# Last attention: split queries and keys stacked in 96 rows through a DRAM scratch

### Which function is being tuned?

```python
# x: (32, 100, 256), kv = ctx: (32, 361, 256), 16 heads of 16
xn  = rmsnorm(x, gq)
kvn = rmsnorm(kv, gkv)
q = (xn @ wq.T).reshape(B, S, NUM_HEADS, HEAD_DIM)
k = (kvn @ wk.T).reshape(B, K, NUM_HEADS, HEAD_DIM)
v = (kvn @ wv.T).reshape(B, K, NUM_HEADS, HEAD_DIM)
scores = jnp.einsum('bshd,bkhd->bhsk', q, k) * HEAD_DIM ** (-0.5)
attn = jax.nn.softmax(scores, axis=-1)
o = jnp.einsum('bhsk,bkhd->bshd', attn, v).reshape(B, S, D_MODEL)
out = xn + (o @ wo.T + bo)
```

### Which lines change?

In the last attention the weights are no longer doubled. The projection of eight heads' queries and of their keys each fill 128 rows once. Their high and low halves are evacuated whole (`qhi`, `qlo`, `khi`, `klo`) and written row by row to scratches in DRAM, and are read back as stacks of 96 rows: two heads of 16 dimensions, each as three groups. For keys the groups are high, low, high, and for queries high, high, low; queries of the two heads stand in separate columns, and the rows of the other head are zero, from a scratch that is cleared once. One score pass then gives high x high, high x low and low x high. The key projection is one product group in place of two, the splits come after the move of even heads on VectorE, and the scores of the next unit wait for the loads of the stacks.

```diff
@@ -89,6 +89,9 @@
 A_FULL = 4
+R3 = 96
+QPITCH = 1000
+QGROUP = 16 * QPITCH - T
...
@@ -124,8 +127,8 @@
     Layer(3, 16, C, WIDE,
-          {(0, 0): "QK", (1, 1): "K", (2, 0): "V", (4, 1): "T", (5, 1): "W"},
-          {"Q": [0], "K": [1, 2], "V": [0, 2], "T": [2], "W": [2]}, {"split": 4}),
+          {(0, 0): "QK", (2, 0): "V", (4, 1): "T", (5, 1): "W"},
+          {"Q": [0], "K": [1], "V": [0], "T": [2], "W": [2]}, {"split": 4}),
 ]
...
@@ -192,10 +195,10 @@
     if n == 3:
-        Kst = [sb(f"kstack{p}", [P, 2, CE], F32R) for p in range(2)]
-        khi = sb("k_hi", [P, 2, C], F32R)
-        Qh = [sb(f"q_hi{p}", [P, UH, T], F32R) for p in range(2)]
-        Ql = [sb(f"q_lo{p}", [P, UH, T], F32R) for p in range(2)]
+        Kst = [sb(f"kstack{p}", [R3, 4, CE], F32R) for p in range(2)]
+        Qst = [sb(f"qstack{p}", [R3, 4, 2, T], F32R) for p in range(2)]
+        khi, klo = sb("k_hi", [P, CE], F32R), sb("k_lo", [P, CE], F32R)
+        qhi, qlo = sb("q_hi", [P, T], F32R), sb("q_lo", [P, T], F32R)
     if n >= 2:
...
@@ -319,10 +325,9 @@
                 if n == 3:
-                    for t in range(2):
-                        for kk in range(KT):
-                            mm = pe.matmul(out[:, t * T:(t + 1) * T], W["wq"][:, kk, (2 * npar + t) * P:(2 * npar + t + 1) * P],
-                                           xT[:, kk, :], start=(kk == 0), stop=(kk == KT - 1))
+                    for kk in range(KT):
+                        mm = pe.matmul(out[:, 0:T], W["wq"][:, kk, npar * P:(npar + 1) * P], xT[:, kk, :],
+                                       start=(kk == 0), stop=(kk == KT - 1))
                 else:
...
@@ -351,7 +356,7 @@
                         pe.wait_ge(split_lo, nbatch + 1)
-                    c0 = (npar if n == 2 else 2 * npar + i) * P
+                    c0 = npar * P
                     for kk in range(KT):
...
@@ -426,11 +431,9 @@
                 if i == 0:
-                    pe.wait_ge(done["Q"].sem, done["Q"].at(u - 1))
-                if i % 4 == 0:
-                    pe.wait_ge(done["K"].sem, done["K"].at(u - 1, i // 4))
-                pe.matmul(out, Qh[par][:, i, :], Kst[par][:, i // 4, :], start=True, stop=False)
-                mm = pe.matmul(out, Ql[par][:, i, :], Kst[par][:, i // 4, :], start=False, stop=True)
+                    pe.wait_ge(q_in.sem, q_in.at(u - 1))
+                    pe.wait_ge(k_in.sem, k_in.at(u - 1))
+                mm = pe.matmul(out, Qst[par][:, i // 2, i % 2, :], Kst[par][:, i // 2, :], start=True, stop=True)
             mm.then_inc(ac_mm.sem, 1)
...
@@ -596,16 +599,14 @@
-                dve.wait_ge(khi3.sem, khi3.at(u, i))
-                dve.scalar_tensor_tensor(Kst[npar][:, i, 0:C], khi[:, i, :].bitcast(F32), W["neg"][:, 0:1], src[:, 0:C],
-                                         ALU.mult, ALU.add).then_inc(done["K"].sem, 1)
+                dve.wait_ge(khi3.sem, khi3.at(u))
+                dve.wait_ge(k_out.sem, k_out.at(u - 1))
+                dve.tensor_tensor(klo[:, 0:C], src[:, 0:C], khi[:, 0:C].bitcast(F32), ALU.subtract).then_inc(done["K"].sem, 1)
             if k == "Q" and n == 3:
                 dve.wait_ge(qhi3.sem, qhi3.at(u))
-                for a in range(4):
-                    rr = slice(32 * a, 32 * a + 32)
-                    ins = dve.scalar_tensor_tensor(Ql[npar][rr, a:UH:4, :], src[rr, 0:2 * T].rearrange("p (t q) -> p t q", t=2), 0.25,
-                                                   Qh[npar][rr, a:UH:4, :].bitcast(F32), ALU.mult, ALU.subtract)
-                ins.then_inc(done["Q"].sem, 1)
+                dve.wait_ge(q_out.sem, q_out.at(u - 1))
+                dve.scalar_tensor_tensor(qlo[:, :], src[:, 0:T], 0.25, qhi[:, :].bitcast(F32),
+                                         ALU.mult, ALU.subtract).then_inc(done["Q"].sem, 1)
             if k in "QK" and n in (1, 2):
...
@@ -712,7 +714,7 @@
                 k = order[m][0]
-                late = n == 0 and k == "K"
+                late = n == 0 and k == "K" or n == 3 and k in "QK"
                 if runs(AUX_WINDOW[k], u) and late == (m not in uses[i, part]):
...
@@ -779,19 +781,17 @@
             if k == "K" and n == 3:
-                act.wait_ge(aux_mm["K"].sem, aux_mm["K"].at(u, i))
-
-                act.wait_ge(done["K"].sem, done["K"].at(u - 1, i))
-                if i == 0:
-                    act.wait_ge(ac_mm.sem, ac_mm.at(u - 1))
-                act.copy(khi[:, i, :], src[:, 0:C]).then_inc(khi3.sem, 1)
+                act.wait_ge(aux_mm["K"].sem, aux_mm["K"].at(u))
+
+                act.wait_ge(done["K"].sem, done["K"].at(u - 1))
+                act.wait_ge(k_out.sem, k_out.at(u - 1))
+                act.copy(khi[:, 0:C], src[:, 0:C]).then_inc(khi3.sem, 1)
             if k == "Q" and n == 3:
                 act.wait_ge(aux_mm["Q"].sem, aux_mm["Q"].at(u))
-                act.wait_ge(ac_mm.sem, ac_mm.at(u - 1))
-                for a in range(4):
-                    rr = slice(32 * a, 32 * a + 32)
-                    ins = act.activation(Qh[npar][rr, a:UH:4, :], src[rr, 0:2 * T].rearrange("p (t q) -> p t q", t=2), ACT.Copy, scale=0.25)
-                ins.then_inc(qhi3.sem, 1)
+
+                act.wait_ge(done["Q"].sem, done["Q"].at(u - 1))
+                act.wait_ge(q_out.sem, q_out.at(u - 1))
+                act.activation(qhi[:, :], src[:, 0:T], ACT.Copy, scale=0.25).then_inc(qhi3.sem, 1)
             if k in "QK" and n in (1, 2):
...
@@ -1016,6 +1016,9 @@
                     sp.dma_start(rsb[:, :], rs_src(0, P)).then_inc(rsb_in, 16)
+                if n == 3:
+                    sp.dma_start(io["qscr"], Kst[1][:, :, :].bitcast(F32).rearrange("p m c -> p (m c)")[:, 0:QPITCH]).then_inc(cleared_rows, 16)
+                    sp.wait_ge(cleared_rows, 16)
             if isinstance(u, int) and u == 1 and io["ahead"]:
...
@@ -1058,6 +1061,33 @@
                     sp.dma_start(rsb[:, :], rs_next).then_inc(rsb_in, 16)
+            if n == 3 and runs(W_N, u):
+
+                def spread_rows(dst, pitch, step, width, s, full):
+                    at = bass.AP(tensor=dst.tensor, offset=dst.offset + s, ap=[[step, 4], [pitch, 32], [1, width]])
+                    return sp.dma_start(at, full[:, 0:width].bitcast(F32))
+
+                sp.wait_ge(q_in.sem, q_in.at(u - 1))
+                sp.sem_inc(sp_gate, 1)
+                sp.wait_ge(qhi3.sem, qhi3.at(u))
+                for s in (0, 1):
+                    spread_rows(io["qscr"], QPITCH, 2 * T, T, 2 * s * QGROUP, qhi).then_inc(q_out.sem, 16)
+                sp.wait_ge(done["Q"].sem, done["Q"].at(u))
+                spread_rows(io["qscr"], QPITCH, 2 * T, T, 4 * QGROUP, qlo).then_inc(q_out.sem, 16)
+                sp.wait_ge(k_in.sem, k_in.at(u - 1))
+                sp.sem_inc(sp_gate, 1)
+                sp.wait_ge(khi3.sem, khi3.at(u))
+                for s in (0, 2):
+                    spread_rows(io["kscr"], 4 * CE, CE, CE, 32 * s * 4 * CE, khi).then_inc(k_out.sem, 16)
+                sp.wait_ge(done["K"].sem, done["K"].at(u))
+                spread_rows(io["kscr"], 4 * CE, CE, CE, 32 * 4 * CE, klo).then_inc(k_out.sem, 16)
+                sp.wait_ge(ac_mm.sem, ac_mm.at(u - 1))
+                sp.sem_inc(sp_gate, 1)
+                sp.wait_ge(q_out.sem, q_out.at(u))
+                rows6 = bass.AP(tensor=io["qscr"].tensor, offset=io["qscr"].offset, ap=[[QGROUP, 6], [QPITCH, 16], [1, UH * T]])
+                sp.dma_start(Qst[npar][:, :, :, :].bitcast(F32).rearrange("p m e q -> p (m e q)"), rows6).then_inc(q_in.sem, 16)
+                sp.wait_ge(k_out.sem, k_out.at(u))
+                sp.dma_start(Kst[npar][:, :, :].bitcast(F32), io["kscr"]).then_inc(k_in.sem, 16)
             if par == 1 and n >= 2 and runs((0, UNITS - 3), u):
...
@@ -2079,7 +2108,6 @@
         "ident": _np.eye(P, dtype=f32), "zeros": _np.zeros((P, 8), f32),
-        "neg": _np.where(_np.arange(P) % 32 >= 16, f32(-1), f32(0))[:, None],
         "cos": cos, "sin": sin, "cos8": (cos / 8).astype(f32), "sin8": (sin / 8).astype(f32), "causal": causal.astype(f32),
```

More of the change, by code:

```diff
@@ L259, in attention @@
     if n == 3:
-        khi3 = sig("khi", W_N, 2)
+        khi3 = sig("khi", W_N, 1)
         qhi3 = sig("qhi", W_N, 1)
+        q_out, k_out = sig("q_rows_out", W_N, 3, 16), sig("k_rows_out", W_N, 3, 16)
+        q_in, k_in = sig("q_stack_in", W_N, 1, 16), sig("k_stack_in", W_N, 1, 16)
+        cleared_rows = nc.alloc_semaphore("a3_q_rows_cleared")
     parts = [(i, part) for i in range(UH) for part in range(2)]
@@ L696, in _ @@
         if n == 3:
-            for p in range(2):
-                dve.memset(Qh[p][:, :, :].bitcast(F32), 0.0)
-                dve.memset(Ql[p][:, :, :].bitcast(F32), 0.0)
+            dve.memset(Kst[1][:, :, :].bitcast(F32), 0.0)
+            for part in (khi, klo):
+                dve.memset(part[:, C:CE].bitcast(F32), 0.0)
         if n >= 2:
             dve.memset(cV[:, :, C:CE + 2], 0.0)
+        if n == 2:
             for p in range(2):
```

(13 more changed lines are left out.)

### What does the profiler show before the change?

One profiled execution on the slowest core, in us unless ns is written; L12 is line 12 of the kernel. 1 busy time (PEld: TensorE's weight loads), 2 busy tenths in 40 slices (PEclk: granted clock), 3 DMA queues, 4 the chain that ended last, 5 costly groups with the idle time before them and its releaser, 6 DMA issues. The chain is left out here.

```text
span 5742.5 us, 130027 instructions
## 1 busy us (share of the span) xinstructions
PE 5106.7 (89%) x38469; PEld 4723.9 (82%) x38469; DVE 3654.0 (64%) x10398; ACT 3294.0 (57%) x9219; POOL 1176.9 (20%) x836
## 2 busy tenths in 40 slices
PE   2899999998989967899997979999997989999999
PEld 1777777787877767788886869999997978898898
DVE  3666666666666655566665647878786756555555
ACT  3566666666666644344444447777775336666665
POOL 0333333333333300122221012222221000000000
PEclk9999999999999988899998989999998999999998
DMA  4333333333333321211222122222222111111111
GB/s 140 104 103 104 102 103 102 99 104 97 102 100 104 94 83 41 60 50 50 51 51 62 41 79 73 74 73 73 76 72 58 30 45 45 42 42 43 42 42 30
DMA packets 335184, 414.72 MB, mean 72 GB/s; under 512 B 109398, under 2 KB 318544, under 8 KB 335056
## 3 DMA queue, kind: packets, MB, share of 16 engines
q1 hardware_dynamic: 335056, 413.09, 25.3%
HBM read 234.25 MB, written 127.56 MB: 63 GB/s over the span
## 5 line engine op out<-in xcount | busy, mean ns | idle before, releaser
L464 PE MATMUL a_ps<-a_values,a_probsT 121*100 121x64 f32 (+2 forms) x10240 | 1194.2, 245 | 140.5 <-DVE a_probsT L665 73.8
L464 PEld LDWEIGHTS a_ps<-a_values,a_probsT 121*100 121x100 f32 (+1 forms) x10240 | 1097.2, 168 | 243.2 <-DVE a_probsT L665 106.0
L767 ACT ACTIVATE a_scores<-a_scores,a_expbias 100x361 f32<-100x361 f32 (+1 forms) x2048 | 1115.0, 546 | 246.7 <-DVE a_recip L671 109.2
L449 PE MATMUL a_ps<-w_ident,a_scores 100*121 100x100 f32 (+1 forms) x5120 | 859.0, 265 | 6.8 <-ACT a_scores L767 4.1
L449 PEld LDWEIGHTS a_ps<-w_ident,a_scores 100*121 100x121 f32 (+1 forms) x5120 | 777.4, 185 | 37.1 <-ACT a_scores L767 21.2
L644 DVE CUSTOM_DVE_ANT_0 a_scores<-a_ps,a_mask 100x361 f32<-100x361 f32 x1024 | 543.6, 531 | 247.9 <-PE a_ps L433 201.7
L878 ACT COPY a_probsT<-a_ps 121x300 f32<-121x300 f32 (+1 forms) x1024 | 373.6, 365 | 405.4 <-PE a_ps L449 400.9
L940 POOL TENSOR_TENSOR a_src_lo<-a_src,a_src_hi 128x724 fp32r<-128x724 f32 (+1 forms) x128 | 192.6, 1505 | 2006.5 <-ACT a_src_hi L872 2006.4
L925 POOL TENSOR_TENSOR a_scores<-a_scores,w_cmask 100x1444 f32<-100x1444 f32 x128 | 386.5, 3019 | 1000.3 <-DMA a_scores<-relpos_skew 993.1
L665 DVE COPY a_probsT<-a_ps 121x300 f32<-121x300 f32 (+1 forms) x1024 | 422.6, 413 | 176.8 <-PE a_ps L449 176.7
L644 DVE CUSTOM_DVE_ANT_0 a_scores<-a_ps,a_scores 100x361 f32<-100x361 f32 x512 | 271.7, 531 | 366.7 <-POOL a_scores L925 185.4
(11 more groups left out here) (251 smaller groups left out, 12359.6 us busy)
## 6 DMA issues: line engine op xcount, KB each, us to landing
relpos_skew<-a_relpos SPq DMA_DIRECT2D x128, 718.8 KB
a_scores<-relpos_skew SPq DMA_DIRECT2D x128, 564.1 KB
a_src<-in_ctxT SPq DMA_DIRECT2D x96, 361.0 KB, 3.3
a_rope_swapped<-a_rope_raw SPq DMA_DIRECT2D x512, 50.0 KB
a_ctx_v<-in_ctxT SPq DMA_DIRECT2D x64, 361.0 KB, 3.1
a_rope_kswapped<-a_rope_kraw SPq DMA_DIRECT2D x256, 50.0 KB
a_rope_kswapped<-a_rope_kraw SPq DMA_DIRECT2D x256, 45.1 KB
attn_out<-a_yout SPq DMA_DIRECT2D x96, 100.0 KB
```

Source lines behind the costliest of these rows:

```text
L449: mm = pe.transpose(ptb[i % 2][0:cn, t * T:(t + 1) * T], S[wpar][:, i, c0:c0 + cn], W["ident"][0:T, 0:T])
L464: mm = pe.matmul(out, PT[i % 2][0:cn, t * T:(t + 1) * T], v, start=(t == 0), stop=(t == last))
L767: act.activation(s, s, ACT.Exp, bias=nb[wpar][:, i:i + 1], scale=1.0, accum_out=sums[wpar][:, i:i + 1]).then_inc(probs.sem, 1)
```

### How long did it take before?

| | |
|---|---|
| median of 3 runs | 5,744.64 us |
| the profiled execution, its own time | 5,744.32 us |
| its span in the trace | 5,742.5 us |
| busy: TensorE, VectorE, ScalarE, GpSimd | 5,106.7, 3,654.0, 3,294.0, 1,176.9 us |
| moved by DMA | 414.72 MB, mean 72 GB/s |
| last attention, stretch 5,000 to 5,200 us: TensorE, VectorE, ScalarE busy | 187.42, 118.46, 124.55 us |
| the same stretch: granted clock, DMA share, GB/s | 0.98, 0.15, 40 |

### What was predicted before the run?

TensorE bounds the last attention before; after, the DRAM loop sets the unit: (15.73 - 13.3) x 64 = 155 us less, plus about 10 us for the first round trip, gives 5,600 us, range 5,530 to 5,695 us.

### Faster or slower?

Run time went up by 5.3%.

The changed kernel takes 6,052.61 us (median of 4 runs, 6,040.99 to 6,052.85) against 5,745.83 us before (4 runs): a ratio of 1.053, 95% interval 1.0517 to 1.0543. It is 307 us slower, where 145 us less was forecast. Over 64 units that is 4.8 us a unit more. A unit, as a mean over the starts of the context loads after 4,800 us (one load for two units), takes 20.1 us where it took 15.9.

A forecast was written before the change was run, and what follows sets the result against it.

The forecast's parts named there:

- What TensorE saves: Last attention, per unit: fewer score passes, key matmuls and query projection, no wait for VectorE's move; 3.9 us, compute 12.4 us.
- the wait of 1.08 us for VectorE's move: Per unit, TensorE waits for VectorE's first move of the transposed probabilities; said to go, as splits come after it.
- the lost cover: Per unit, 0.5 us taken back: the low score pass had also covered the move on heads without a projection.
- the loop through DRAM: Last attention: key stores, then loads, before the next unit's scores; sets the unit at about 13.3 us, 0.9 us handed back.
- the size of the key stores: Six writes per unit, 556 KB of them keys; key stores put at about 5 us by scaling.
- a store of 718.8 KB: Measured transfer used for scaling the key stores: 5.74 us until the dependent load was issued.
- the stated scaling: Key stores and key load scaled by size above an assumed fixed 2 us: about 5 us and 4.3 us.
- The way to the other side: Small packets and contention stretch the round trip to 16.5 us per unit, 5,800 us in all; slower given 0.10.

### Why was the prediction wrong?

**The main cause.** The change made the kernel slower because each unit's scores wait for a round trip of keys and queries through DRAM, whose transfers were written with an outermost dimension of 4 (stores) and 6 (query load) and so kept only a quarter to three eighths of the DMA engines busy in the store phase. With the outermost dimension of the key stores alone made 16, same bytes and same pieces in another order, the kernel took 5,783.1 us in place of 6,052.6; with the query transfers spread as well it took 5,694.8 us, against 5,743.7 us for the kernel before, and with every transfer spread and the rows in their right places 5,711.1. With no round trip at all it took 5,565.6 us, so the round trip as written costs 487 us, and 358 of them come from how narrowly it is spread. At the end of the store phase the DMA share was 0.24 to 0.27 with an outermost dimension of 4 in the key stores; it was 0.48 with 8 and 0.66 with 16, and the time from the first key store to the key load 9.5, 5.9 and 4.6 us. The Trainium skill (DMA: Bandwidth & Descriptors, "Why a DMA increments its semaphore by 16 and not by 1") gives the rule for it, the largest divisor up to 16 of the slowest dimension of both sides. The shares with 4 and 8 agree with it; that with 16 is below 1 over 3.5 us and 0.94 in the microsecond from 5,223 us.

**What TensorE saves was right.** Eight score passes, six key matmuls, half of the query projection and the wait of 1.08 us for VectorE's move were put at 3.9 us a unit, with 0.5 us handed back for the lost cover: 12.4 us. With the round trip left out the unit takes 12.33 us as a mean of 46 units, and the kernel 178 us less than before. Waits for the moves then sum to 3.3 us in 600.

**That the loop through DRAM, and not TensorE, sets the unit was right.** In the changed kernel TensorE waits 158.5 us of 600 for the key load, 5.3 us a unit at 20.1 us each. The forecast had 0.9 us there.

**The step that failed is the size of the key stores.** They were put at about 5 us, scaled by bytes from a store of 718.8 KB that took 5.74 us. They took 9.5 us. The forecast's loop was 3.8 us to the keys' low half, 5 us for the stores and 4.3 us for the load, 13.3 us with the queries; the unit shown had 5.2, 9.5 and 5.8 us, so 4.5 of the 7.2 us that were missing lie in the stores. Scaling by bytes fails where the two transfers are not spread alike, and the borrowed store has 100 rows outermost where the key stores have 4. By the rule of the Trainium skill, an estimate, it runs on 10 engines, 72 KB each. The trace of the kernel before fits this: the DMA share was 0.58 and 0.57 in the two microseconds from 1,018 us, inside that store, where 10 of 16 would be 0.63. With an outermost dimension of 8 in the key stores, 68 KB for each of 8 engines, they measured 5.8 to 5.9 us, which fits, while 4 engines have 136 KB each. With 16 they measured 4.5 to 4.7 us: the forecast's 5 us was that of a well spread store. Its fixed 2 us was an assumption that no run here tests.

**The load was somewhat longer.** It was put at 4.3 us, though the stated scaling (3.3 us for 361 KB, 2 us of it fixed) gives only 4.0. It has a median of 4.9 us to landing; in the unit shown, 5.83 us lie between its issue and the scores. With the query transfers spread as well as the key stores it lands in 4.3 us.

**The clock was left out.** The forecast has no term for it and counted the wait for the load as idle time alone. Before the change the clock was 0.98 in this attention. In the changed kernel it was 0.72 over 600 us: it fell to 0.50 (1.2 GHz) in the wait of some 7 us, and was still there when the scores began, so that key matmuls came every 0.30 us, where they came every 0.17 us in the kernel before. The keys' low half was ready 4.94 us after the first scores, where 3.8 us were reckoned, which lengthens the same loop. TensorE was busy 439.65 us of 600, 14.7 us a unit, against 12.2 us for the same matmuls with no round trip, at 0.97: 2.5 us a unit that pay for nothing. Wait and slow clock together are 7.8 us a unit, which is the whole difference between the two units of 20.1 and 12.3 us. The trace shows the clock fall in the wait, and without the round trip neither is there.

**The way to the other side was named, with another cause and too small a price.** The forecast gave one chance in ten to a unit of 16.5 us through small packets and contention, and 5,800 us. Small pieces were not it: they were the same with 4, 8 and 16. Contention may have been a smaller part: with the key stores alone spread, the key load took 6.3 us to landing behind the narrow query load, and 4.3 us once the query transfers were spread too, which brought 88 us.

### What carries over to other kernels?

Before a transfer is put into a loop that the next step waits for, look at the outermost dimension of both of its sides: at 4, 9.5 us, at 16, 4.6 us, for the same bytes. A duration taken from another transfer may be scaled by bytes only when both are spread alike; the DMA share of a window inside the transfer (0.25 or 1.0 here) tells it. And a wait of several microseconds put before TensorE was paid twice here, once as the wait and once at half clock after it.

### What was not expected of the hardware?

- TensorE ran at 0.84 and 0.83 of its clock over 600 us when all transfers were spread (rows permuted, and rows in their right places), though it waited for the keys only 17 or 18 us in all, and was busy 579. Before the change it waited 38.8 us in 600 for the moves, and the clock was 0.97 to 0.99. The kernel with all transfers spread and rows permuted shows it in these windows, around a wait of 0.89 us that ended at 5,000.48:

```profile
4996.00:4999.00 3.00, 3.00 (x29) 2.86 (x28) 2.42 (x10) 1.41 (x4) 0.00 (x0) 1.00 0.77 226
4999.00:5002.00 3.00, 2.11 (x12) 2.05 (x13) 0.97 (x5) 1.27 (x4) 0.00 (x0) 0.61 0.57 166
5002.00:5005.00 3.00, 3.00 (x14) 2.98 (x13) 0.58 (x5) 1.30 (x4) 0.00 (x0) 0.50 0.52 114
5005.00:5008.00 3.00, 3.00 (x16) 3.00 (x16) 1.50 (x6) 1.00 (x3) 0.00 (x0) 0.50 0.70 202
```

  Busy all through, it stays at 0.50 for 6 us. With no round trip the clock was 0.97; the stacks hold a constant there, and whether the operands matter to the clock was not tried. By subtraction, the clock is most of what the spread round trip still costs: 129 us lie between 5,694.8 and 5,565.6 us, and the waits of 16.6 us in 600 come to some 26 us over 64 units of 14.5 us. TensorE's busy time a unit, 14.0 against 12.2 us, says the same, 115 us over 64 units. Why waits this short bring the clock down here, and the longer ones of the kernel before did not, stays open; heavier DMA traffic beside TensorE (155 against 42 GB/s) was not tried by itself.
- A busy DMA engine seems to have moved more in stores to the scratch than in loads from it: 79 to 88 GB/s at shares of 0.24 to 0.27 are 18 to 21 GB/s for each busy engine, 234 GB/s at all 16 is 15 GB/s. The windows of the stores also hold part of the query load, so this is an estimate, and the reason stays open. More engines on the loads would not have been the cure; they all worked already.
